# A graph kernel's count matrix from one 192-column one-hot per tile, transposed on TensorE

## The diff under test

The tiles are taken one after the other, 16 tiles to a group. The source's 128-column one-hot becomes the weights, so that the sources stand on the partitions of the counts, and each tile has one one-hot of 24 destinations times 8 source parts, 192 columns, at a place that goes by the tile's number; a product adds into the bank, or the two banks, that it touches, and each bank is cleared first by a product with zeros. ScalarE copies a group's counts twice, as their sign (B) and as they are (A). TensorE transposes A block by block, ScalarE copies that, and 16 DMAs of 256 KB place it in AT, which only later layers read. The two directions of the binary matrix are added in PSUM by products with the identity; ScalarE takes the sign of the left half into S, VectorE the right half, each with half of the row sum. Two S blocks are in flight instead of four. The low part of W0 moves from GpSimd to VectorE; adding the bias to x moves into GpSimd's loop over the degrees, and the bias is loaded behind the placing DMAs. Group 0's one-hots are made ahead of the branch, and the sorted path is its first side.

```diff
-TPW = TILES // NW
-BEFORE = 3
-VIS = TPW + 2 * BEFORE
-CHUNK = TPW * WG
-ACT_COLS = 6
-ACT_FROM = 3
+TG = TILES // NG
+DPT = N // TILES
+BELOW = 10
+REACH = 24
+RC = REACH * SH
...
-GCN_BANKS = (0, 1, 4, 5)
-BT_BANKS = (2, 3, 6, 7)
+GCN_BANKS = (0, 3, 4, 5)
+SUM_BANKS = ((1, 2), (6, 7))
+AT_BANKS = (6, 7)
+LAST_AT_BANKS = (4, 5)
+AT_RING = 4
+
+
+def turn_bank(i, m):
+    return (4 if i == 0 else 6) + m % 2
...
-            for g in range(NG):
-
-                sp.wait_ge(win_staged, g + 1)
-                for q in range(WG):
-                    row = (g * WG + q) * WD
-                    sp.dma_start(AT[row % P:row % P + WD, row // P, :].bitcast(F32).rearrange("p (a n) -> p a n", a=SH),
-                                 stage[:, g % 4, q, :]).then_inc(win_placed[g % 4], 16)
+            for n in range(2 * NB):
+
+                sp.wait_ge(at_kept, n + 1)
+                sp.dma_start(AT[:, n // 2, 512 * (n % 2):512 * (n % 2) + 512].bitcast(F32), at_stage[:, n % AT_RING, :])\
+                    .then_inc(at_placed[n % AT_RING], 16)
+            for i in range(AT_RING):
+                sp.wait_ge(at_placed[i], 16 * 2 * NB // AT_RING)
...
             sp.wait_ge(y_done, NB)
+            sp.dma_start(bias0[:, :], bias0_in.partition_broadcast(P)).then_inc(bias0_ld, 16)
...
-            pool.wait_ge(w0_split, 1)
-            split_lo(w0_lo[:, :, :], w0_raw[:, :, :], w0_hi[:, :, :], w0_split)
-            def x_biased(m):
-
-                pool.wait_ge(ln_norm[0], m + 1)
-                nc.gpsimd.tensor_tensor(x[:, m, :], x[:, m, :], bias0[:, :], ALU.add).then_inc(xb_ready, 1)
-
-            def binary(m):
-
-                for g in (2 * m, 2 * m + 1):
-                    pool.wait_ge(win_placed[g % 4], 16 * WG * (g // 4 + 1))
-                nc.gpsimd.tensor_scalar(B[:, m, :], AT[:, m, :].bitcast(F32), 1.0, None, ALU.min).then_inc(b_ready, 1)
-
             pool.wait_ge(bias0_ld, 16)
-            for m in range(1, NB):
-                ln_rows(0, m)
-                x_biased(m - 1)
-                binary(m - 1)
-            x_biased(NB - 1)
             for m in range(NB):
 
-                pool.wait_ge(s_rows, m + 1)
+                pool.wait_ge(s_left, m + 1)
+                pool.wait_ge(s_right, m + 1)
                 d = S[:, m, m * P:(m + 1) * P]
-                link(nc.gpsimd.tensor_scalar(degs[:, DEG0, m:m + 1], degs[:, ROWSUM, m:m + 1], 1.0, None, ALU.add))
+                link(nc.gpsimd.tensor_scalar(degs[:, DEG0, m:m + 1], degs[:, ROWSUM, m:m + 1], rowsum1[:, m:m + 1], 1.0, ALU.add, ALU.add))
                 nc.gpsimd.tensor_tensor(degs[:, DINV0, m:m + 1], degs[:, DEG0, m:m + 1], nhalf[:, 0:1], ALU.pow).then_inc(dinv0_ready, 1)
                 nc.gpsimd.tensor_tensor(d, d.bitcast(F32), ident[:, :], ALU.add).then_inc(s_ready, 1)
+                x_biased(m)
...
+            def counted(g):
 
                 act.wait_ge(win_done, g + 1)
-                if g >= 4:
-                    act.wait_ge(win_placed[g % 4], 16 * WG * (g // 4))
-                copy(stage[:, g % 4, :, :], bank[g % 4][:, :].rearrange("p (q n) -> p q n", q=WG), win_staged)
-
-            def next_cols(g):
-                if g + 3 < NG:
-
-                    if g:
-                        act.wait_ge(act_cols, g + 3 - ACT_FROM)
-                    near(g + 3)
-                    one_hot(g + 3)
+                counts = bank[g % 3][:, :].rearrange("p (d h) -> p h d", h=SH)
+                dsts = slice(g * 512 // SH, (g + 1) * 512 // SH)
+                nc.scalar.activation(B[:, :, dsts], counts, ACT.Sign).then_inc(win_kept, 1)
+                copy(A[:, :, dsts], counts, win_kept)
+
+            def placed(k, banks):
+
+                for q in range(2):
+                    act.wait_ge(at_done, 2 * k + q + 1)
+                    n = 2 * k + q
+                    if n >= AT_RING:
+                        act.wait_ge(at_placed[n % AT_RING], 16 * (n // AT_RING))
+                    copy(at_stage[:, n % AT_RING, :], bank[banks[q]][:, :], at_kept)
+
+            def y_copy(m):
+                act.wait_ge(y_done, m + 1)
+                copy(y[:, m, :], bank[3][:, :], y_kept)
+
+            def s_columns(m):
+
+                act.wait_ge(sums_done, 2 * m + 1)
+                nc.scalar.activation(S[:, m, 0:512], bank[SUM_BANKS[m % 2][0]][:, :], ACT.Sign,
+                                     accum_out=degs[:, ROWSUM, m:m + 1]).then_inc(s_left, 1)
 
             for kt in range(NB):
                 normalise(0, kt, x[:, kt, :])
-                staged(2 * kt)
-                next_cols(2 * kt)
-                staged(2 * kt + 1)
+                if kt:
+                    counted(2 * kt - 1)
+                counted(2 * kt)
+                if kt == NB - 1:
+                    counted(NG - 1)
                 turn_hi(0, kt)
-                next_cols(2 * kt + 1)
+                if kt == 1:
+                    act.wait_ge(small_ld, 48)
+                    copy(wg_hilo[:, :, 0:8], wg_raw[:, :, :], wg_hi_done)
+                if kt == 1:
+                    act.wait_ge(w0_split, 2)
                 if kt:
-                    act.wait_ge(y_done, kt)
-                    copy(y[:, kt - 1, :], bank[4 + (kt - 1) % 2][:, :], y_kept)
-            act.wait_ge(y_done, NB)
-            copy(y[:, NB - 1, :], bank[4 + (NB - 1) % 2][:, :], y_kept)
+                    placed(kt - 1, AT_BANKS)
+                    y_copy(kt - 1)
+            s_columns(0)
+            y_copy(NB - 1)
+            placed(NB - 1, LAST_AT_BANKS)
+            s_columns(1)
             act.wait_ge(y_kept, NB)
             for m in range(NB):
                 act.wait_ge(dinv0_ready, m + 1)
                 copy(y_hi[:, m, :], y[:, m, :], y_hi_ready, scale=degs[:, DINV0, m:m + 1])
+                if m + 2 < NB:
+                    s_columns(m + 2)
...
-            def cols_of(c):
-
-                own = CHUNK - (ACT_COLS if c >= ACT_FROM else 0)
-                shape = [P, own // 2, SL, 2]
-                idx = sT[:, c * CHUNK:c * CHUNK + own].rearrange("p (t o h) -> p t o h", o=1, h=2).broadcast_to(shape)
-                j = jconst[:, 0:SL, :].rearrange("p (o n) h -> p o n h", o=1).broadcast_to(shape)
-                return nc.vector.tensor_tensor(oh_cols[c % 5][:, 0:own // 2, :, :], idx, j, ALU.is_equal)
-
-            def rows_of(g):
-
-                shape = [P, WG * VIS // 2, P, 2]
-                idx = rel[:, g * WG:(g + 1) * WG, :].rearrange("p w (t o h) -> p (w t) o h", o=1, h=2).broadcast_to(shape)
-                j = jconst[:, :, :].rearrange("p (o n) h -> p o n h", o=1).broadcast_to(shape)
-                return nc.vector.tensor_tensor(oh_rows[g % 2][:, :, :, :], idx, j, ALU.is_equal)
-
-
-            for a in range(0, VIS, TPW):
-                n = min(TPW, VIS - a)
-                tiles = jT[:, a:a + TILES].rearrange("p (w f) -> p w f", f=TPW)[:, :, 0:n]
-                base_w = wbase[:, :].rearrange("p (w o) -> p w o", o=1).broadcast_to([P, NW, n])
-                last = nc.vector.tensor_tensor(rel[:, :, a:a + n], tiles, base_w, ALU.subtract)
-            last.then_inc(rel_ready, 1)
-            cols_of(0)
-            cols_of(1)
-
-            def sorted_path():
-                dve.wait_ge(rel_ready, 1)
-                for kt in range(NB):
-                    for g in (2 * kt, 2 * kt + 1):
-                        if g >= 2:
-
-                            dve.wait_ge(win_done, g - 1)
-                        if 2 <= g + 1 < NG:
-                            cols_of(g + 1)
-                        rows_of(g).then_inc(oh_ready, 1)
-                        if g == 0:
-                            first_stats(0)
-                        if g == 2 * kt and kt + 1 < NB:
-                            first_stats(kt + 1)
-                    if kt:
-                        turn_lo(0, kt - 1)
+            dve.wait_ge(idx_kept, 2)
+            dve.wait_ge(consts, 4)
+
+            def one_hot(out, idx, g, width):
+
+                shape = [P, TG // 2, width, 2]
+                tiles = idx[:, g * TG:(g + 1) * TG].rearrange("p (t o h) -> p t o h", o=1, h=2).broadcast_to(shape)
+                j = jconst[:, 0:width, :].rearrange("p (o n) h -> p o n h", o=1).broadcast_to(shape)
+                return nc.vector.tensor_tensor(out[g % 3][:, :, :, :], tiles, j, ALU.is_equal)
+
+            def group(g):
+                one_hot(oh_cols, sT, g, SL)
+                return one_hot(oh_rows, rel, g, RC)
 
             def first_stats(kt):
                 dve.wait_ge(x_ld[kt], 16)
                 ln_stats(0, kt, x[:, kt, :])
 
+            def w0_low():
+                dve.wait_ge(w0_split, 1)
+                nc.vector.tensor_tensor(w0_lo[:, :, :], w0_raw[:, :, :], w0_hi[:, :, :].bitcast(F32), ALU.subtract).then_inc(w0_split, 1)
+
+            group(0).then_inc(first_rows, 1)
+            first_stats(0)
+
+            def sorted_path():
+                dve.wait_ge(first_rows, 1)
+                nc.vector.engine_nop().then_inc(oh_ready, 1)
```

(254 more changed lines are left out.)

18 lines of the change are left out of this document (6 added, 12 removed).

## The computation

```python
def _L0_gnn_ref(x, edge_index, weight, bias):      # 1024 nodes, 32768 edges, D = 512
    adj = jnp.zeros((n, n), dtype=x.dtype)
    adj = adj.at[edge_index[0], edge_index[1]].set(1.0)
    adj = adj.at[edge_index[1], edge_index[0]].set(1.0)
    adj = adj + jnp.eye(n, dtype=x.dtype)
    deg = jnp.sum(adj, axis=1)
    dinv = 1.0 / jnp.sqrt(deg)
    adj = adj * dinv[:, None] * dinv[None, :]
    return adj @ (x @ weight) + bias
...
edge_index = jnp.stack([src, dst])                 # sorted by dst
x = x + _L0_gnn_ref(_layernorm(x), edge_index, L0_gnn_weight, L0_gnn_bias)
x = x + _L0_ffn_ref(_layernorm(x)[None], ...)[0]   # 8 experts and a shared one
x = x + _L1_gnn_ref(_layernorm(x), edge_index, ...)# 7 propagations: segment_sum over the edges
x = x + _L1_ffn_ref(_layernorm(x)[None], ...)[0]
```

## Baseline

| what | before |
|---|---|
| time, median of 3 runs | 794.57 us (792.76 to 795.35) |
| profiled execution: time, span | 794.22 us, 792.5 us |
| TensorE (PE) busy | 719.9 us, 91% |
| VectorE (DVE) busy | 398.8 us, 50% |
| ScalarE (ACT) busy | 212.1 us, 27% |
| GpSimd (POOL) busy | 268.7 us, 34% |
| from 57 to 93 us: PE, DVE, ACT, POOL busy | 30.44, 35.90, 29.00, 35.02 us of 36.00 |
| mean granted TensorE clock | 0.972 |

### One profiled run, no edit

One profiled execution on the slowest core, in us unless ns is written; L12 is line 12 of the kernel. 1 busy time (PEld: TensorE's weight loads), 2 busy tenths in 40 slices (PEclk: granted clock), 3 DMA queues, 4 the chain that ended last, 5 costly groups with the idle time before them and its releaser, 6 DMA issues.

```text
span 792.5 us, 9652 instructions
## 1 busy us (share of the span) xinstructions
PE 719.9 (91%) x3679; PEld 587.4 (74%) x3680; DVE 398.8 (50%) x592; ACT 212.1 (27%) x341; POOL 268.7 (34%) x236
## 2 busy tenths in 40 slices
PE   1688889999999999958999999999999999996965
PEld 1677768688888888744888888888888888885851
DVE  5999765573333333845733323333233332335968
ACT  1588624522212222214221121211212111110332
POOL 2999945465444444244320020100200102013411
PEclk9999999999999999978999999999999999999897
DMA  5122231011111200031101010010100101030005
GB/s 189 34 57 55 58 120 54 2 58 51 54 53 53 77 29 0 1 101 60 53 1 54 0 54 1 0 53 0 53 0 0 53 0 52 1 119 27 26 1 106
DMA packets 27353, 34.91 MB, mean 44 GB/s; under 512 B 2843, under 2 KB 15899, under 8 KB 27190
## 3 DMA queue, kind: packets, MB, share of 16 engines
q1 hardware_dynamic: 26742, 33.39, 12.8%
q0 software_dynamic: 576, 1.05, 1.0%
HBM read 24.99 MB, written 5.24 MB: 38 GB/s over the span
## 4 chain that ended last, share of the span: by engine, by line
PE 73%; POOL 11%; DVE 6%; issue 6%; DMA 2%; ACT 1%; SPq 1%; DVEq 0%; POOLq 0%; ACTq 0%
PE bank L1290 71%; POOL veps L487 3%; POOL B L507 3%; PE bank L1304 1%; POOL w_lo L491 1%; POOL rstd L485 1%; POOL veps L484 1%; DMA bias<-bias_in 1%; POOL x L501 1%; DVE qtmp_x L1210 1%; DVE S L993 1%; POOL wc_lo L491 1%; DVE xq L1215 1%; SPq L368 1%; ACT xh L622 0%
## 5 line engine op out<-in xcount | busy, mean ns | idle before, releaser
L1290 PE MATMUL bank<-c_hi,AT 128*128 128x512 f32 x448 | 176.2, 393 | 0.0
L1290 PE MATMUL bank<-c_lo,AT 128*128 128x512 f32 x448 | 175.5, 392 | 0.0
L491 POOL TENSOR_TENSOR wc_lo<-wc_raw,wc_hi 128x2048 fp32r<-128x2048 f32 x8 | 36.7, 4591 | 263.2 <-ACT wc_hi L613 256.0
L613 ACT ACTIVATE c_hi<-b,degs 128x512 fp32r<-128x512 f32 x56 | 40.4, 724 | 276.8 <-DVE b L1103 259.1
L1103 DVE SCALAR_TENSOR_TENSOR b<-bank,degs,b 128x512 f32<-128x512 f32 x56 | 42.0, 750 | 120.8 <-PE bank L1290 116.9
L1290 PE MATMUL bank<-wc_hi,xT_hi 128*128 128x512 f32 x256 | 99.8, 390 | 0.0
L1290 PE MATMUL bank<-wc_hi,xT_lo 128*128 128x512 f32 x256 | 99.6, 389 | 0.0
L1290 PE MATMUL bank<-wc_lo,xT_hi 128*128 128x512 f32 x256 | 99.6, 389 | 0.0
L1290 PEld LDWEIGHTS bank<-c_hi,AT 128*128 128x128 f32 x448 | 85.0, 190 | 17.7
L1290 PEld LDWEIGHTS bank<-c_lo,AT 128*128 128x128 f32 x448 | 84.9, 190 | 17.6
L1098 DVE TENSOR_TENSOR b<-bank,b 128x512 f32<-128x512 f32 x56 | 38.6, 689 | 89.2 <-PE bank L1290 89.2
(11 more groups left out here) (189 smaller groups left out, 1133.0 us busy)
## 6 DMA issues: line engine op xcount, KB each, us to landing
w_raw<-w_in SPq DMA_DIRECT2D x18, 512.0 KB, 3.8
wc_raw<-wc_in SPq DMA_DIRECT2D x8, 1024.0 KB, 5.5
AT<-stage SPq DMA_DIRECT2D x64, 64.0 KB, 2.6
x<-x_in SPq DMA_DIRECT2D x8, 256.0 KB, 4.7
x_spill<-x SPq DMA_DIRECT2D x8, 256.0 KB, 2.4
xr<-x_spill SPq DMA_DIRECT2D x1, 2048.0 KB, 7.9
out<-b SPq DMA_DIRECT2D x8, 256.0 KB, 3.1
w_raw<-w_in SPq DMA_DIRECT2D x1, 1024.0 KB, 8.4
```

The source lines that it names most:

```text
L491: nc.gpsimd.tensor_tensor(out_lo, raw, hi.bitcast(F32), ALU.subtract).then_inc(done, 1)
L613: nc.scalar.activation(out_ap, in_ap, ACT.Copy, scale=scale).then_inc(done, 1)
L1290: return nc.tensor.matmul(out_ap, lhsT, rhs, start=start, stop=stop)
```

## On the chip

Change in run time: +0.93%.

The changed kernel took 801.48 us (median of 5 runs, 799.41 to 802.79) where the kernel before took 794.10 us in the same rounds: a ratio of 1.0093, 95% interval 1.0075 to 1.0112. It is 0.9% slower, about 7.4 us. Its profiled span is 799.7 us against 792.5 us.

The account below looks back on a forecast made before the run. Up to about 103 us, VectorE in the counting loop and then the last count rows' DMA were taken as the bound; about 11 us earlier and 14 to 15 later gave 798 us, range 788 to 805.

Parts of the forecast that it names:

- The counting loop gains, and TensorE becomes its bound: Counting loop: a block costs VectorE about 7.0 us, TensorE about 8.0 instead of 9.82; eight blocks gain about 14 us.
- GpSimd's degrees wait for a bias that is asked for late: Behind the counting loop: degrees start near 94.5 us after two 2.5 us transfers, first product with S near 97, not 108.1.
- The loop over k becomes a round through ScalarE, VectorE and TensorE, 4.6 us a step: Loop over k: with two S blocks in flight, ScalarE's high part waits behind the next block's left half; about 4.6 us a step.
- Fourteen to fifteen microseconds lost there: Loop over k, 12.8 us before: slower steps cost some fifteen us more in all, entered as about 14 to 15 later.
- The sum: Whole kernel: about 11 us earlier at the first product with S, about 14 to 15 later in the loop: 798 us.
- The way to the other side: Counting loop: at VectorE's 7.0 us a block, not 8.0, it brings 6 to 8 us more, 791 us; faster given 0.26.
- GpSimd's bias addition (1.28 us a block) fits inside a step: Loop over k: the bias addition moved into it, 1.28 us a block, fits inside a step of about 4.6 us.

## Looking back

### Why the prediction was right, and where its terms were off

The kernel became 0.9% slower: 801.5 us against 794.1, where 798 was forecast with a range of 788 to 805. The direction and the mechanism held; two terms were mis-sized, and that their errors partly cancel in the sum is luck.

The main cause: the new sums take two PSUM banks for a block of S, so two blocks fit beside the GCN's four accumulators where four fitted before, and the loop over k became a serial round. Put back to one bank a block and four in flight, with the bias as late as in the changed kernel, the kernel took 784.7 us; with the bias early as well, 769.9 us; and that last kernel with nothing changed but two blocks in flight instead of four, 795.2 us. Of these 25.3 us about 16 are the round itself and about 9 a lower TensorE clock that came with it (an estimate from the lengths of its steps and of the products behind them). The way S is made is not the cause: with two blocks in flight and the bias early the kernel took 791.6 us with the new sums and 795.2 with the old transposes and maximum. The second cost is the bias that waits for the placing of the counts: with it loaded at the start and added ahead of the degrees, the changed kernel took 791.6 us, 9.9 us less.

Point by point:

- **The counting loop gains, and TensorE becomes its bound.** Right. A block was forecast at 8.0 us and took 7.41. The terms named for it (one-hot products of two groups, y products, transposes) add up to 7.75 us; in the trace the first two took 6.07, the transposes 1.33. VectorE's one-hots for a group of tiles took 1.14 and 1.67 us from start to start, the 2.82 us that were forecast. That rate had been the faster of two in the kernel before, where the block's other group took 3.65 us (57.20 us in its timeline) with GpSimd making B beside it; the change takes that work out of the loop. The loop's last y product but one was forecast to end at 82 us and ended at 76.8, some 21.6 us earlier than before. With the bias early and S made as before, the new counting and the smaller moves ahead of it were worth 23.9 us (769.9 against 793.8), so this gain is real and was fully lost behind it.
- **GpSimd's degrees wait for a bias that is asked for late.** Right in kind. Degrees were forecast from 94.5 us and the first product with S at 97; they came at 89.8 and 93.1, since the loop ended earlier. The bias itself took 4.70 us, not 2.5; the expert weights were asked for right behind it, but whether they slowed it was not tested.
- **The loop over k becomes a round through ScalarE, VectorE and TensorE, 4.6 us a step.** Right: 4.8 us (115.57 to 120.41 us: products and sums 2.6, half of S 0.7, y_hi 0.6, y_lo 0.8, signals). The degree that y_hi of that step needs was ready at 116.15 us by GpSimd's timeline, and y_hi started at 118.74: it stood in ScalarE's order behind the half of S of the next block, which stood behind TensorE.
- **Fourteen to fifteen microseconds lost there.** Too little: from the first product with S to the end of the last y_hi the loop took 35.02 us instead of 12.66, 22.4 us more. The sum took every step at the full clock. Three of the six steps took 6.2 to 6.7 us. The granted clock in two bursts of the changed kernel (window, its length, then busy time with instructions of PE, PEld, DVE, ACT and POOL, the clock, DMA share, GB/s):

```profile
93.07:97.50 4.43, 4.43 (x13) 3.00 (x15) 0.00 (x0) 0.00 (x0) 2.24 (x4) 0.54 0.23 86
...
110.79:113.30 2.51, 2.51 (x13) 1.83 (x15) 0.00 (x0) 0.00 (x0) 1.94 (x3) 1.00 0.00 0
```

  The same products and sums (13 records in each window) took 4.43 us at a granted clock of 0.54, near the lower of the two levels (1.2 of 2.4 GHz), and 2.51 us at 1.00. The first burst came after 10.57 us in which TensorE did nothing. In the kernel before the loop over k kept TensorE busy throughout, and the clock was 1.00 there. The Trainium skill says in "TensorE: Matmul & The Clock Gate" (HAM oscillation) that long idle gaps between matmuls bring the lower clock back in the middle of a kernel; this burst, after its 10.57 us, agrees. The other two slow steps followed idle times of less than 2 us. The three slow steps are together 4.8 us longer than three of 4.8 us. The other 3 us of the error were not taken apart; a round of 4.8 us and not 4.6, five times over, is 1 of them.
- **The sum.** 11 us earlier and 14 to 15 later were forecast. It was 15.2 us earlier at the first product and 22.4 us more in the loop: 7.2 us, as between the spans, where the forecast had 4. The first term was sized 4 us too small, the second 8.
- **The way to the other side: the counting loop runs at VectorE's 7.0 us a block, and the kernel takes 791 us.** Half of it came: 7.41 us a block lies between the 8.0 of the forecast and 7.0, but with TensorE as the bound. It was not enough, because the loop behind it lost more as well.
- **GpSimd's bias addition (1.28 us a block) fits inside a step.** Right for the changed kernel: with the addition out of that loop its steps still took 4.8 us or more. With four blocks in flight it no longer fits; there GpSimd paced the loop at 2.96 us a step.

The costs do not add up: late bias alone 14.8 us (784.7 against 769.9), the new S alone 21.6 us (791.6 against 769.9), both 31.6 us. In the changed kernel the serial round covers GpSimd's pace (2.96 us a step with four blocks in flight and the late bias, where TensorE's own is 2.4). The round goes through the program order of ScalarE and VectorE as well. Whether another order of ScalarE's and VectorE's work, with two blocks in flight, would win part of it back was not tried.

### What to carry to other kernels

A buffer count is a term of the sum: when a change makes an intermediate twice as large and halves how many can be in flight, follow one item around its loop, through each engine's program order, and compare that round with the busiest engine's share of a step. Here the round took 4.8 us beside 2.6 us of TensorE's work in it, and two blocks in flight instead of four cost 25.3 us with the lower clock that came with them, more than the change's whole gain of 23.9 us. And a small load must not be put behind a long chain because its buffer is convenient: the bias was given the place of W0's low part, which the last y product still reads, and cost 10 us there.

### What the runs showed of the hardware that was not expected

The lower clock came with short, repeated idle times of TensorE. With the bias early there was no long idle time ahead of the loop, and TensorE waited 1.55 to 2.04 us before each step; half of the steps still took 6.1 to 6.4 us, with a granted clock of 0.63 in their bursts. The length of one idle time does not decide it: in the counting loop of the kernel before TensorE waited 1.81 us once in each block of 9.82 us, and the clock was 1.00 from 57 to 93 us. The rate changes inside a burst: in the changed kernel's step from 99.78 us the first products follow each other after 0.23 us, and from 100.90 us on after 0.43 us. What decides which bursts fall is not shown by these runs. Here the serial round cost more than its sum at the full clock.

Operations of GpSimd and of VectorE on SBUF took turns. The one-hot of 3,072 columns in the changed kernel, and in the kernel with the old S and the early bias, where GpSimd adds the bias to eight blocks meanwhile (timelines: start, duration, engine, line and operation):

```profile
63.68 1.75 DVE L882 TENSOR_TENSOR oh_rows<-rel,jconst 128x3072 bf16<-128x3072 bf16 x1
```

```profile
63.55 15.06 POOL L502 TENSOR_TENSOR x<-x,bias 128x512 f32<-128x512 f32 x8
64.64 2.84 DVE L872 TENSOR_TENSOR oh_rows<-rel,jconst 128x3072 bf16<-128x3072 bf16 x1
```

VectorE's operation took 2.84 instead of 1.75 us. Of the 15.06 us of GpSimd's eight additions the first four, beside the one-hots, took 10.1 us, the last four, after them, 1.27 us each. Beside each other the two engines' operations end in turn: GpSimd at 65.9, VectorE at 67.5, then 68.6, 69.7, 70.9, 72.5 and 73.6 us. From one end to the next it is 1.1 to 1.6 us, about what that operation takes alone, so each appears to wait until the other's is done. The Trainium skill states in "GPSIMD Engine Reference" (8. Key points) that GpSimd shares its SBUF interfaces with VectorE, with contention where VectorE's operation has two inputs in SBUF; the trace agrees, for the one-hots have two.
